# Issuing seven small loads after a large load has landed, in a four-layer graph network

**Profiler page.** The page is one execution under the profiler, slowest core; times in us unless marked ns, Lnnn a source line. Parts: engine busy times, 40 slices in busy tenths (PEclk is TensorE's granted clock), DMA queues, the critical chain, the costliest instruction groups (busy, mean ns, idle before and its releaser), DMA issues.

```text
span 1795.9 us, 25017 instructions
## 1 busy us (share of the span) xinstructions
PE 1508.1 (84%) x10173; PEld 1162.9 (65%) x10173; DVE 1152.7 (64%) x1963; ACT 835.1 (47%) x1253; POOL 165.4 (9%) x133
## 2 busy tenths in 40 slices
PE   5988696999940028669999999999999999998998
PEld 5843385864830027566877868778796877866887
DVE  4677988415999989866556465655646556465571
ACT  4737651736888036544344443444434344444220
POOL 5960011010100003300000000000000000000001
PEclk9999898999975559889999999999999999999999
DMA  8530000000041000204526154351524525197000
GB/s 301 199 106 1 0 1 1 1 0 1 1 174 67 0 1 25 76 1 87 92 40 113 28 106 73 71 107 27 107 47 87 92 41 111 28 198 159 0 7 25
DMA packets 269380, 116.71 MB, mean 65 GB/s; under 512 B 248614, under 2 KB 260376, under 8 KB 268500
## 3 DMA queue, kind: packets, MB, share of 16 engines
q1 hardware_dynamic: 269268, 115.14, 28.1%
HBM read 36.39 MB, written 17.44 MB: 30 GB/s over the span
## 4 chain that ended last, share of the span: by engine, by line
PE 62%; DVE 17%; ACT 10%; issue 7%; DMA 3%; SPq 0%; DVEq 0%; POOL 0%; POOLq 0%; ACTq 0%
PE psum L726 26%; PE psum L792 16%; PE psum L541 9%; ACT psum L946 6%; PE psum L547 4%; PE psum L641 3%; DVE slot_p L1369 2%; DVE small L1372 2%; DVE slot_u L1475 2%; PE psum L616 2%; DMA slot_b<-in_adj 2%; DVE slot_b L1490 1%; PE psum L601 1%; DVE slot_p L1418 1%; DVE slot_k L1477 1%
## 5 line engine op out<-in xcount | busy, mean ns | idle before, releaser
L792 PE MATMUL psum<-slot_h,slot_p 128*128 128x256 f16 (+2 forms) x2904 | 330.7, 272 | 1.6 <-DMA slot_p<-slot_r 1.0
L726 PE MATMUL psum<-slot_k,slot_v 128*128 128x512 f16 (+2 forms) x1584 | 318.0, 355 | 12.7 <-DVE slot_b L1605 6.9
L792 PEld LDWEIGHTS psum<-slot_h,slot_p 128*128 128x128 f16 (+2 forms) x2904 | 286.0, 99 | 36.6 <-DVE slot_x L1614 1.9
L726 PEld LDWEIGHTS psum<-slot_k,slot_v 128*128 128x128 f16 (+1 forms) x1584 | 156.8, 99 | 156.3 <-DVE slot_b L1605 8.2
L1139 ACT ACTIVATE psum<-psum,small 128x1354 f32<-128x1354 f32 (+1 forms) x88 | 119.9, 1362 | 271.5 <-DVE small L1590 271.5
L1331 DVE SCALAR_TENSOR_TENSOR slot_p<-slot_b,small 128x1354 f32<-128x1354 f32 x126 | 201.1, 1660 | 2.7 <-DVE small L1316 2.7
L946 ACT ACTIVATE psum<-slot_b,small 128x1354 f32<-128x1354 f32 (+1 forms) x122 | 168.0, 1377 | 37.9 <-DVEq L1326 37.9
L726 PE MATMUL psum<-slot_t,slot_b 128*128 128x170 f16 x2304 | 176.1, 238 | 2.5 <-DVE slot_t L1557 2.5
L726 PEld LDWEIGHTS psum<-slot_t,slot_b 128*128 128x128 f16 x2304 | 173.5, 98 | 3.2 <-DVE slot_t L1557 2.8
L1586 DVE CUSTOM_DVE_ANT_0 psum<-psum,slot_a 128x1354 f32<-128x1354 f32 (+1 forms) x88 | 138.2, 1571 | 37.1 <-PE psum L726 37.1
L661 PE MATMUL psum<-ident,small 128*1 128x128 f32 x4 | 1.2, 394 | 136.7 <-DVE small L1427 126.9
(11 more groups left out here) (228 smaller groups left out, 2511.7 us busy)
## 6 DMA issues: line engine op xcount, KB each, us to landing
bias<-slot_u SPq DMA_DIRECT2D x10, 677.0 KB, 3.9
slot_a<-bias SPq DMA_DIRECT2D x1, 6770.0 KB
slot_b<-adj_transposed SPq DMA_DIRECT2D x10, 677.0 KB, 5.0
slot_b<-in_adj SPq DMA_DIRECT2D x2, 2708.0 KB, 15.6
adj_transposed<-slot_a SPq DMA_DIRECT2D x2, 2560.0 KB
slot_w<-in_L_gnn_Wout SPq DMA_DIRECT2D x8, 256.0 KB, 3.2
adj_transposed<-slot_a SPq DMA_DIRECT2D x1, 1650.0 KB
slot_u<-in_L_gnn_U SPq DMA_DIRECT2D x6, 256.0 KB, 4.6
```

The costliest lines, as they stand in the source:

```text
L726: last = nc.tensor.matmul(dst, lhs(pl), rhs(pr), start=(first and n == 0 and m == 0), stop=(final and n == len(pieces) - 1 and m == len(PA ...
L792: last = nc.tensor.matmul(dst, pT2[n % 2][0:ROWS[k], part, k, 0:ROWS[i]], vw[0:ROWS[k], other, k, :], start=(part == HI and k == 0 and oth ...
```

**Starting point.**

- time, median of 3 (us): 1798.81 (1797.68 to 1799.24)
- profiled execution's own time / its span (us): 1797.73 / 1795.9
- busy: TensorE / VectorE / ScalarE / GpSimd: 84% / 64% / 47% / 9%
- chain that ended last, by engine: TensorE 62%, VectorE 17%, ScalarE 10%, issue 7%, DMA 3%
- its share on the adjacency's load: 2%
- DMA, first 44.9 us (first of 40 slices): 301 GB/s

**Reference program.**

```
h = relu(layernorm(x))
x = x + ((1 - t) * (h @ weight) + t * (adj @ (h @ weight)))     # layer 0
h = relu(layernorm(x))
x = x + layer1(h, adj, W1, W2, W3, U1, U2, U3, gamma, beta)     # Q = X W1, K = X W3, logits = Q W2 K^T,
                                                                # top-p softmax, two steps, layernorm * gamma + beta
x = x + layer2(relu(layernorm(x)), adj, ...)                    # 8 heads; entries with adj == 0 are masked
x = x + layer3(relu(layernorm(x)), adj, ...)                    # sparse attention and convolution
```

**Change tried.** SyncE's queue waits until the second and the third adjacency group (with the tail) have landed before it issues t, W1, W3 (twice), W2, gamma and beta. All that stands behind them in the queue follows later too.

```diff
                 sp.dma_start(rows_b[:, full[0]:full[-1] + 1, :],
                              rows_of(adj, full[0], full[-1] + 1)).then_inc(s_adj_in[b], 16)
             sp.dma_start(rows_b[0:RL, TL, :], adj[TL * P:N, :]).then_inc(s_adj_in[2], 16)
+            sp.wait_ge(s_adj_in[1], 16)
+            sp.wait_ge(s_adj_in[2], 32)
             sp.dma_start(ts, t_gate.partition_broadcast(P)).then_inc(s_w_in, 16)
             sp.dma_start(w1, col_tiles(W1)).then_inc(s_w_in, 16)
             for twin in range(2):
```

**Effect.** About level: a run takes 0.22% more time than it did.

| | before | after |
|---|---|---|
| time, median of 20 runs each (us) | 1797.63 (1795.43 to 1799.24) | 1801.51 (1797.92 to 1804.93) |
| ratio | | 1.0022, 95% interval 1.0015 to 1.0029 |
| span of the profiled execution (us) | 1795.9 | 1800.5 |
| busy: TensorE / VectorE (us) | 1508.1 / 1152.7 | 1511.0 / 1161.8 |

The account below looks back on a forecast made before the run. The prediction took the kernel's start to be bound by the adjacency load, landing at 33.5 us as before. Late weights exposing 0 to 0.6 us summed to +0.3 us, 1799.1 us; it predicted 1799.2 us, range 1794.5 to 1802.5.

Parts of the forecast that it names:

- The adjacency lands at 33.5 us as before: Start of the kernel: the adjacency load the chain waits on would land at 33.5 us, unchanged by moving seven small transfers.
- The rival in which the small loads slowed the adjacency's 74-row tail: Kernel start: small transfers sharing engines cause TensorE's 6.17 us idle; adjacency lands near 27.5 us, kernel about 1793 us; faster 0.13.
- The small weights arrive at 39 to 40.7 us: Before TensorE's first matmul needing a small weight, at 40.08 us: weights land at 39 to 40.7 us, exposing 0 to 0.6 us.
- The stores of the masked adjacency copies (the bias stores) start some 6 us later: SyncE's queue behind the small loads: bias stores start some 6 us later, off the chain; no time added to the sum.
- The sum: Whole kernel: adjacency unchanged plus 0 to 0.6 us exposed by late weights, giving +0.3 us, 1799.1 us.
- "same": Whole kernel: time the same as before, chance 0.80, against faster 0.13 and slower 0.07.

**Why the prediction was right on its range and wrong on its sum.**

- The adjacency lands at 33.5 us as before: right. It landed at 33.26 us, and while TensorE waited for it the DMA engines were busy 0.11 to 0.13 of their time, as much as two of 16, with no small load in flight. The rival in which the small loads slowed the adjacency's 74-row tail, for 1793 us, fell with that: the tail was as slow without them.
- The small weights arrive at 39 to 40.7 us and make TensorE wait 0 to 0.6 us: too late an arrival, and harmless. The last one was issued at 35.23 us and landed at 37.3 us; TensorE started on W1 0.5 us earlier than before. With the small loads late as in the change, but the first two stores sent ahead of them, earlier than before, the kernel took 1795.94 us, 0.11% less than before (interval 0.02% to 0.20%).
- The stores of the masked adjacency copies (the bias stores) start some 6 us later, off the chain of waits, and so at no cost: this is the step that failed. The delay was of that size (issued at 36.93 us instead of 30.25) and the stores are indeed not on the chain before, but they free GpSimd's ring of two buffers. GpSimd's third tile started at 43.37 us instead of 37.09, and the rest of its work was about as late. From 114 us it ran over VectorE's additions on the adjacency's diagonal, 10.25 us instead of 4.61. VectorE then made the low halves of layer 1's queries and keys (what their rounding to float16 leaves) later, and TensorE, which needs them for the logits, waited 4.11 us instead of 1.15 and lost clock.
- The sum was +0.3 us and should have been about +4: 1801.51 us measured against 1799.2 predicted. The range of 1794.5 to 1802.5 held it, by luck: the sum had no term for what happened, its only cost, the late weights, did not arise, and it started from 1798.81 us, the median of three runs, where twenty gave 1797.63. From 1798.81 us the measured 3.9 us lead to 1802.7, outside the range. The chance of 0.80 for "same" rested on the step that failed; the measured ratio is 1.0022 (1.0015 to 1.0029), small but clear of 1.

The main cause of the slower time is the collision of GpSimd's delayed additions with VectorE's. With the stores alone held until GpSimd's third tile started at 43.8 us, and the small loads early, the kernel took 1801.50 us, as with the change; with the change and GpSimd's additions moved behind VectorE's low halves it took 1795.50. The late small loads take part only through what stands behind them in the queue: the wait in front of them holds its issue too, and with them just ahead GpSimd got its buffer 6.4 us after the first store's issue instead of 3.5.

Half of the delay was not enough. With the stores alone held to 37.1 us, where the change issues them, GpSimd's third tile started at 40.58 us, the diagonal additions took 7.74 us, and the kernel took 1796.58 us with no loss. VectorE has spare time there: before, it waited 2.7 us in all for its inputs between the low halves. In the run with half of the delay the additions ended at 122.45 us, 0.21 us of that was left, and TensorE's wait had not grown; where they ended at 124.66 us (the change) nothing was left and the wait was 4.11 us.

Then the price grows, because TensorE's granted clock fell from 1.00 to 0.50 in the wait, at about 127 us, and came back only at about 134 us: of the 4.24 us by which layer 1's last logits are late, 1.80 us are the later start and 2.44 us the slower stretch behind it, where the first six matmuls of the logits took 2.53 us instead of 1.42. No run held the clock up, so this split is read from the trace alone. The 4.24 us are a net figure: TensorE came to the product ahead of the logits 1.58 us earlier than before, so the collision and the clock together cost 5.8 us. That fits the 6 us between the change (1801.51) and the change with GpSimd's additions moved (1795.50).

**What to carry to other kernels.**

A wait put into a queue that issues in order delays all that stands behind it: list those transfers too, and for each store ask which buffer it frees, which engine waits for that buffer, and where that engine's work then falls. That an engine's own results are needed late does not make its delay free; look at which other engine it will now run beside. Here the cost had a threshold: half of the delay cost nothing and all of it cost 4 us. How near the threshold is does not show in the last engine's wait, which was 1.15 us both before and with half of the delay, but in the gaps of the engine that feeds it: VectorE's waits between its low halves, 2.7 us before and 0.21 us with half of the delay.

**What the runs showed of the hardware.**

VectorE's instructions waited for GpSimd's. VectorE's diagonal additions, with two inputs from SBUF, in the kernel before and in the one after (minimum, median and maximum ns of one):

```profile
L1278 DVE TENSOR_TENSOR slot_a<-slot_a,ident x11: 222/280/811, 115.2 to 119.6; 128x128 f32<-128x128 f32 x10, 74x74 f32<-74x74 f32 x1
```

```profile
L1280 DVE TENSOR_TENSOR slot_a<-slot_a,ident x11: 750/809/2974, 114.4 to 123.9; 128x128 f32<-128x128 f32 x10, 74x74 f32<-74x74 f32 x1
```

Free of GpSimd one takes 0.28 us. Beside GpSimd's additions of beta (8.05 us for eleven, one every 0.73 us) it takes 0.81 us, and the two engines alternate, one VectorE addition to each of GpSimd's. The one that met GpSimd's pass of 3.04 us took 2.97 us. GpSimd lost little: its eleven additions took 7.55 us when they were moved behind VectorE's low halves. So here the loss goes by the number and the length of GpSimd's instructions that are met.

GpSimd's other pass let VectorE go sooner. In the run with the stores held to 43.5 us the first diagonal addition met that pass, recorded as 4.78 us long, from 113.28 to 118.06 us, and took 3.77 us. It ended at 117.33 us, 0.73 us before the pass did, and five more slipped through before the next pass held one up from 118.27 us; the eleven together took 10.72 us, hardly more than 10.25. The same pass let another VectorE instruction with two inputs go 0.85 us before its recorded end in two runs (with the stores held to 37.1 us, at 110.36 us against 111.21). That is as far as the trace goes, and spans on GpSimd are rough; why this pass lets go early was not tried.

The Trainium skill (SBUF — State Buffer, "Who interferes with whom") says that a VectorE instruction with two inputs in SBUF contends with a GpSimd instruction that reads SBUF, and that what they contend for, a pair of ports, is an exclusive lock. The trace agrees, with 0.28, 0.81 and 2.97 us for the same addition.
